# Another order for the loads and the preparations ahead of the block loop of a four-layer conditional kernel

**Trace summary.** How to read it: one execution, slowest core, us unless ns; L and a number is a source line. 1 busy time by engine, 2 the same in 40 slices (tenths; PEclk the granted TensorE clock), 3 DMA queues, 4 the chain that set the end, 5 groups by cost and what they waited for, 6 DMA issues and landing times.

```text
span 281.3 us, 13447 instructions
## 1 busy us (share of the span) xinstructions
PE 246.4 (88%) x5226; PEld 182.1 (65%) x5226; DVE 201.8 (72%) x397; ACT 132.0 (47%) x221; POOL 105.1 (37%) x203
## 2 busy tenths in 40 slices
PE   0089899868799699999999999999999998999975
PEld 0054644445677588778777877787778767668854
DVE  2982989699579685989598869877996898360031
ACT  3041075344439252856284619462935492535031
POOL 6050674317421442254225422643264316410350
PEclk9999999999999799999999999999999999999979
DMA  5979824378667723776377547745774885177311
GB/s 154 366 147 230 169 77 135 103 246 222 203 171 235 238 77 86 224 220 184 114 218 216 161 128 224 214 143 154 221 216 135 229 242 152 42 227 233 107 40 40
DMA packets 35953, 48.80 MB, mean 174 GB/s; under 512 B 11201, under 2 KB 16065, under 8 KB 35794
## 3 DMA queue, kind: packets, MB, share of 16 engines
q1 hardware_dynamic: 35922, 48.38, 60.5%
HBM read 44.17 MB, written 4.19 MB: 172 GB/s over the span
## 4 chain that ended last, share of the span: by engine, by line
PE 73%; DVE 8%; SPq 6%; issue 6%; DMA 5%; ACT 1%; POOL 0%; DVEq 0%
PE pB L709 9%; PE pB L742 8%; PE pB L660 7%; PE pB L664 6%; PE pB L661 6%; PE pX L635 5%; PE pV L650 4%; DMA ffn_s<-ffn_w_dram 4%; PE pB L777 3%; PE pX L602 3%; PE pB L778 3%; PE pV L656 3%; PE pX L660 3%; PE pV L622 3%; SPq L272 3%
## 5 line engine op out<-in xcount | busy, mean ns | idle before, releaser
L368 POOL COPY rw<-e3t_s 128x128 f32 x128 | 38.6, 302 | 51.4 <-issue 41.8
L342 POOL TENSOR_TENSOR sc<-sc,rmax 128x512 f32<-128x512 f32 x32 | 33.6, 1049 | 58.4 <-DVE rmax L1056 58.3
L742 PE MATMUL pB<-rw,hT 128*32 128x128 f32 x960 | 33.2, 279 | 2.1 <-issue 1.7
L461 ACT ACTIVATE ex<-sc 128x512 f32<-128x512 f32 x32 | 20.1, 628 | 21.8 <-POOL sc L342 21.7
L742 PEld LDWEIGHTS pB<-rw,hT 128*32 128x32 f32 x960 | 25.3, 111 | 7.6 <-issue 7.6
L709 PE MATMUL pB<-rw,hT 128*32 128x128 f32 x896 | 27.6, 274 | 1.6 <-issue 1.6
L465 ACT ACTIVATE hT<-pB 128x512 f32<-128x512 f32 x28 | 16.7, 595 | 19.7 <-PE pB L664 19.6
L709 PEld LDWEIGHTS pB<-rw,hT 128*32 128x32 f32 x896 | 23.8, 110 | 3.1 <-issue 2.6
L1046 DVE TENSOR_SCALAR kb<-pX,bqk,cols_s 128x512 f32<-128x512 f32 x32 | 24.2, 800 | 0.7 <-PE pX L664 0.7
L660 PE MATMUL pB<-x_h,ffn_h 128*128 128x512 f32 x50 | 21.5, 430 | 3.4 <-DVE x_h L1107 2.4
L1062 DVE STREAM_TRANSPOSE pt<-ex 128x512 f32<-128x512 f32 x32 | 22.3, 697 | 2.2 <-ACT ex L461 2.2
(11 more groups left out here) (185 smaller groups left out, 514.7 us busy)
## 6 DMA issues: line engine op xcount, KB each, us to landing
rw<-w_d SPq DMA_DIRECT2D x128, 256.0 KB, 3.0
rw<-fc2t_dram SPq DMA_DIRECT2D x4, 768.0 KB, 13.8
xT<-xt_dram SPq DMA_DIRECT2D x8, 256.0 KB, 2.8
xN<-xn_dram SPq DMA_DIRECT2D x8, 256.0 KB, 2.6
w_d<-rw SPq DMA_DIRECT2D x4, 512.0 KB, 3.2
out_dram<-o_s SPq DMA_DIRECT2D x7, 256.0 KB, 2.7
e3t_s<-e3t_dram SPq DMA_DIRECT2D x1, 1024.0 KB, 12.0
ffn_s<-ffn_w_dram SPq DMA_DIRECT2D x1, 896.0 KB, 11.0
```

Source lines behind the costliest of these rows:

```text
L342: pool.tensor_tensor(sc[:, g % 2, :, :], sc[:, g % 2, :, :], rmax[:, g % 2, :].unsqueeze(2).to_broadcast([P, H, S]), ALU.subtract).then_in ...
L368: pool.tensor_copy(rw[:, r, :, SHARED:D], e3t_s[:, bass.ds(e, 1), :, :].rearrange("p o c n -> p (o c) n"))\
L742: last = mm(ps[S * q:S * q + S, P * g:P * g + P], hT[:, c, tok], rw[:, Q4 * g + q, c, :], start=(c == 0), stop=(c == FC - 1))
```

**Starting point.**

- median of 3 runs: 282.57 us
- profiled execution: 283.04 us
- its span: 281.3 us
- granted TensorE clock, mean: 0.988
- PE busy: 246.4 us (88%)
- DVE busy: 201.8 us (72%)
- ACT busy: 132.0 us (47%)
- POOL busy: 105.1 us (37%)
- DMA queue q1: 48.38 MB, 60.5% of 16 engines
- `rw<-w_d`: 128 issues of 256 KB
- `rw<-fc2t_dram`: 4 issues of 768 KB
- `e3t_s<-e3t_dram`: 1 issue of 1024 KB

**Computes.**

```python
x = x + L0(x, types)        # tanh(x W1 + b1) v -> masked softmax -> pooled / count
x = x + L1(x, u_prev, idx)  # 16 heads of 8; sparse (by table of indices) or dense bias, by lam
# L2: per sequence, with the common low-rank factors and the expert's own
hidden_i = x @ wi.T + 2 * (x @ common_wi_a.T) @ common_wi_b.T + expert_lora(x, ids2, wi_a, wi_b)
hidden_o = relu(hidden_i) @ wo.T + 2 * (... common_wo ...) + expert_lora(relu(hidden_i), ids2, wo_a, wo_b)
# L3: gelu(x fc1 + b); 96 output channels shared (fc2_w), 32 from experts_w[ids3]
```

**Patch.** ScalarE issues the loads of `xT` of block 0, W1, `b1v` and the rank factors; SyncE the others, in a new order. Each load has its own semaphore. The load of `e3t` comes behind `xN` and `xT` of block 1, `xT` of block 2 and the four loads of `fc2t` behind the 16 fetches of block 0's matrices. The ids and the strength of the bias (14 small steps) go from VectorE to GpSimd, as do the sums of wi and wo with their common products, which ScalarE now evacuates. The shared part of a combined matrix, before one f32 product with the identity, becomes two f32r products (high and low part of wo). PE runs the scorer, the common products and pooling ahead of turning the factors; the bias of blocks 2 to 7 is computed by GpSimd in step 1, that of block 1 by VectorE. GpSimd's wait for `ld_rw` at the head of step 1 is not touched, and `N_RW` stays 5.

```diff
         def _(sp):
-            sp.dma_start(ints_s[:, :], ints).then_inc(ld_small, 16)
-            sp.dma_start(bools_s[:, :], bools).then_inc(ld_small, 16)
-            sp.dma_start(cols_s[:, :], cols).then_inc(ld_small, 16)
-            for k, of in ((slice(0, TH * A0), slice(0, TH * A0)), (slice(TH * A0, P), slice(0, A0))):
-                sp.dma_start(b1v_s[k, :], cols[of, C_B1:C_V + S]).then_inc(ld_small, 16)
+            sp.dma_start(ints_s[:, :], ints).then_inc(ld_ints, 16)
+            sp.dma_start(cols_s[:, :], cols).then_inc(ld_cols, 16)
+            sp.dma_start(bools_s[:, :], bools).then_inc(ld_bools, 16)
...
             sp.sem_inc(st_out, 16)
-            load_xT(0)
-            for dst, src in ((attn_s, attn_w), (rank_s, rank_w)):
-                sp.dma_start(dst[:, :], src).then_inc(ld_attn, 16)
+            sp.dma_start(attn_s[:, A_Q:A_END], attn_w[:, A_Q:A_END]).then_inc(ld_attn, 16)
+            load_xN(0)
             sp.dma_start(ffn_s[:, 0:W_I], ffn_w[:, 0:W_I]).then_inc(ld_ffa, 16)
-            load_xN(0)
             sp.dma_start(ffn_s[:, W_I:W_END], ffn_w[:, W_I:W_END]).then_inc(ld_ffb, 16)
-            sp.dma_start(e3t_s[:, :, :, :], e3t).then_inc(ld_rw, 16)
-            for c in range(FC):
-                sp.dma_start(rw[:, :, c, 0:SHARED],
-                             fc2t[:, c, :].unsqueeze(1).to_broadcast([P, ROWS, SHARED])).then_inc(ld_rw, 16)
             load_xN(1)
             load_xT(1)
+            sp.dma_start(e3t_s[:, :, :, :], e3t).then_inc(ld_rw, 16)
             for c in range(FC):
                 sp.wait_ge(w2_sb, 2 * c + 2)
                 sp.dma_start(w2_d[:, :, D * c:D * c + D].rearrange("e p d -> p e d"),
                              w2_s[:, :, c, :]).then_inc(st_w2, 16)
+            load_xN(2)
             sp.wait_ge(ids_sb, 1)
             sp.wait_ge(st_w2, 16 * FC)
-            load_xN(2)
-            load_xT(2)
             for g in range(G):
                 expert_weights2(0, g)
+            load_xT(2)
+            for c in range(FC):
+                sp.dma_start(rw[:, :, c, 0:SHARED],
+                             fc2t[:, c, :].unsqueeze(1).to_broadcast([P, ROWS, SHARED])).then_inc(ld_rw, 16)
             load_xN(3)
             load_xT(3)
...
         def _(pool):
...
+            prepare_strength()
+            prepare_ids()
             pool.wait_ge(wqk_sb, 1)
             pool.tensor_tensor(wqk_p[1][:, :], attn_s[:, A_Q:A_V], wqk_p[0][:, :], ALU.subtract).then_inc(wqkl_sb, 1)
             spread_factors()
+            pool.wait_ge(ld_ffb, 16)
+            add_product(1, W_O, wo_t)
+            pool.wait_ge(woh_sb, 1)
+            pool.tensor_tensor(wo_p[1][:, :], ffn_s[:, W_O:W_END], wo_p[0][:, :], ALU.subtract).then_inc(wol_sb, 1)
+            add_product(2, W_I, wi_t)
+            subtract_max(0, 0)
+            subtract_max(0, 1)
             weight_lows(0, H_FC1, 1, 0)
             pool.wait_ge(prep, P_BO)
             biased_x1(0)
-            of_sparse, of_dense, both = bias_steps(G, TILES)
...
-            subtract_max(0, 0)
-            subtract_max(0, 1)
-            weight_lows(H_FC1, H_I, 2, W_FC1)
             subtract_max(0, 2)
             subtract_max(0, 3)
-            weight_lows(H_I, H_END, 3, W_I)
+            weight_lows(H_I, H_END, 2, W_I)
+            weight_lows(H_FC1, H_I, 3, W_FC1)
...
                 subtract_max(n, 3)
+                if isinstance(n, int) and n == 1:
+                    bias_rest(2 * G, 5 * G)
+                    bias_rest(5 * G, TILES)
                 expert_weights(n - 1, 4, ROWS)
...
         def _(act):
-            act.wait_ge(ld_small, 16 * N_SMALL)
-
-            act.activation(lam[:, :], cols_s[:, C_U:C_U + TILES], ACT.Exp, scale=-LAM_RATE).then_inc(prep_act, 1)
+            act.dma_start(xT[:, :], xt[0]).then_inc(ld_xT, 16)
+            act.dma_start(attn_s[:, A_W1:A_W1 + A0], attn_w[:, A_W1:A_W1 + A0]).then_inc(ld_w1, 16)
+            for k, of in ((slice(0, TH * A0), slice(0, TH * A0)), (slice(TH * A0, P), slice(0, A0))):
+                act.dma_start(b1v_s[k, :], cols[of, C_B1:C_V + S]).then_inc(ld_b1v, 16)
+            act.dma_start(rank_s[:, :], rank_w).then_inc(ld_rank, 16)
...
+            def expert_part(k):
...
+                mm([pB1, pB2][half][:, :], eoa_t[:, P * c:P * c + P], eob_d[:, H4 * half:H4 * half + H4, :],
+                   start=True, stop=False)
+
+            def shared_part(k):
...
+                for n, w in enumerate(wo_p):
+                    last = mm([pB1, pB2][half][:, :], ident_r[:, :],
+                              w[:, P * c:P * c + P].unsqueeze(1).to_broadcast([P, H4, D]), start=False, stop=n == 1)
+                last.then_inc(w2_ps, 1)
...
-            pe.wait_ge(ld_small, 16 * N_SMALL)
-            pe.wait_ge(ld_attn, 16 * N_ATTN)
+            pe.wait_ge(ld_w1, 16)
             pe.sem_inc(fin_ps, G)
             scorer_in(0)
-            turn_factors()
-            prepare_wo()
             pe.wait_ge(vs_sb, 1 + G)
             scorer_out(0)
+            pe.wait_ge(ld_rank, 16)
+            prepare_wo()
             prepare_wi()
-            expert_wo(0)
-            pe.wait_ge(prep_pool, 1 + Q4)
-            prepare_last_bias()
-            pe.wait_ge(eoa_sb, 1)
             pooling(0)
+            pe.wait_ge(ld_cols, 16)
+            turn_factors()
             pe.wait_ge(wqkl_sb, 1)
             keys(0)
             queries(0)
-            pe.wait_ge(prep, P_BO)
+            expert_part(0)
+            expert_part(1)
+            pe.wait_ge(ld_attn, 16)
             values(0)
-            expert_wo(1)
+            shared_part(0)
+            shared_part(1)
             scores(0, 0)
+            prepare_biases()
             expert_wo(2)
             scores(0, 1)
+            pe.wait_ge(prep, P_BO)
             scorer_in(1)
             expert_wo(3)
```

More of the change, by code:

```diff
@@ L101, in cond_resid_kernel @@
         oh_e = sb("oh_e", [P, E2])
+        ident_r = sb("ident_r", [P, P], F32R)
         intf = sb("intf", [P, I_END])
@@ L112, in cond_resid_kernel @@
         ntab = sb("ntab", [P, S])
+        off = sb("off", [P, S])
         lam = sb("lam", [P, TILES])
@@ L159, in cond_resid_kernel @@
         eoa_t = x3b
+        wo_p = x3p
+        wi_t, wo_t = x3T, x2T
         hT = sb("hT", [P, FC, TOK])
@@ L168, in cond_resid_kernel @@
         o_s = sb("o_s", [P, G, D])
+        itmp = o_s[:, :, :].rearrange("p g d -> p (g d)")[:, 0:B]
         pX = ctx.enter_context(nc.psum_tensor("pX", [P, 2048], F32))
@@ L183, in cond_resid_kernel @@
         score_cols = pX[:, :].rearrange("p (h w) -> p h w", w=P)[:, :, 0:S]
-        ld_small, ld_attn, ld_rw = sem("ld_small"), sem("ld_attn"), sem("ld_rw")
+        ld_ints, ld_cols, ld_bools, ld_b1v = sem("ld_ints"), sem("ld_cols"), sem("ld_bools"), sem("ld_b1v")
+        ld_w1, ld_attn, ld_rank, ld_rw = sem("ld_w1"), sem("ld_attn"), sem("ld_rank"), sem("ld_rw")
         ld_ffa, ld_ffb = sem("ld_ffa"), sem("ld_ffb")
@@ L191, in cond_resid_kernel @@
         w_high, w_low = sem("w_high"), sem("w_low")
+        tmp_sb, sum_sb, ident_sb = sem("tmp_sb"), sem("sum_sb"), sem("ident_sb")
+        woh_sb, wol_sb = sem("woh_sb"), sem("wol_sb")
+        pprep = sem("pprep")
         bias_sb = sem("bias_sb")
@@ L226, in at, with bias_steps @@
             eng.wait_ge(s, value)
-        N_SMALL, N_ATTN, N_RW = 5, 2, 1 + FC
+        N_RW = 1 + FC
         PREP_VEC = [0]
-        def bias_steps(first, last):
+        PREP_POOL = [0]
+        def bias_steps(first, last, temp=None):
             n = last - first
@@ L239, in by_tile @@
                 return x[:, first:last].unsqueeze(2).to_broadcast([P, n, S])
-            b, t = bias[:, first:last, :], btmp[:, first:last, :]
+            b, t = bias[:, first:last, :], btmp[:, 0:n, :] if temp is None else temp
             return ((b, by_token(ltab), by_tile(sparse), ALU.mult),
-                    (t, by_token(ntab), by_tile(dense), ALU.mult), (b, b, t, ALU.add))
+                    (t, by_token(off), by_tile(dense), ALU.mult), (b, b, t, ALU.add))
         block = ctx.enter_context(nc.Block())
@@ L329, in _ @@
                 pool.memset(vb[S * q:S * q + S, :, :, q, DH:DH + 1], 1.0).then_inc(prep_pool, 1)
-            pool.wait_ge(ld_small, 16 * N_SMALL)
+            pool.wait_ge(ld_b1v, 32)
             pool.wait_ge(vs_sb, 1)
@@ L335, in _ @@
                 pool.tensor_copy(vspread[k, g, :], b1v_s[k, 1:1 + S]).then_inc(vs_sb, 1)
+            pool.wait_ge(ld_cols, 16)
             for hg in range(HG):
@@ L338, in _, with step, wrap @@
                 pool.tensor_copy(bqk[k, :], cols_s[k, C_BQ + hg:C_BK + hg + 1:HG]).then_inc(bqk_sb, 1)
+            def step(ins):
+                PREP_POOL[0] += 1
+                ins.then_inc(pprep, 1)
+                pool.wait_ge(pprep, PREP_POOL[0])
+            def wrap(col, n):
+                x = intf[:, col:col + B]
+                step(pool.tensor_scalar(itmp, x, 0.0, float(n), ALU.is_lt, ALU.mult))
+                step(pool.tensor_tensor(x, x, itmp, ALU.add))
```

(206 more changed lines are left out.)

3 lines of the change are left out of this document (removed).

**Effect.** The kernel now needs 8.9% more time.

The changed kernel takes 307.05 us (median of 10 runs, 305.02 to 309.88) against 282.15 us for the kernel before beside it: 24.9 us slower, ratio 1.0891 with a 95% interval of 1.0847 to 1.0935. Ratios leave out the slower executions of each kernel, so they can differ a little from the quotient of the two medians. The profiled execution of the changed kernel took 309.05 us, 2.0 us above the median, and spans 307.2 us. PE is busy for 247.0 us in it, before for 246.4 us: what grew is its idle time.

What follows compares the result with a forecast made beforehand. Ahead of the loop, one load queue and then PE bound the kernel; behind that, GpSimd's wait for fc2t decides. The sum was 282.6 + 13 - 2 = 293.6 us, predicted as 293.5 us, range 286 to 299 us.

Steps and rivals of the forecast that it cites:

- Main cause of the loss: GpSimd's first subtraction of step 1 waits for fc2t, now queued behind the 16 fetches: near 75.5 us, 13 us later than before.
- the stall would be passed on whole: Step 1: the 13 us delay counts in full, as scores, exponentials and block 0's hidden layer all follow the subtraction.
- The length of the wait: From the fetches' start to GpSimd's first subtraction of step 1: fetches 17.4 us, fc2t 14.2 us, with xT of block 2 33 us.
- Where the wait begins: End of the preparation: the fetches of block 0's matrices should begin near 42.5 us, against 56.59 us before.
- The first scores: PE in the preparation: first scores near 24 us instead of 35.63 us, thanks to a second load queue.
- 11.02 us wait for the factors: PE ahead of the first scores: with a second queue, the scorer and common products run during this wait.
- these moved steps beside the path: Steps moved to or from GpSimd and VectorE: said to lie beside the forecast sum, with no time given them.
- From the first scores to the fetches: Preparation, PE working almost without a gap: 21 us before, less 2.4 us for the identity products.
- cheaper identity products: Combined matrices on PE: 0.86 us a half becomes two f32r products of about half that, six halves, 2.4 us less.
- The recovery of 1 to 2 us behind the wait: Behind the wait for fc2t: 1 to 2 us returns, since block 0's matrices have all landed by then.
- The other side: Preparation ends much earlier or fc2t streams beside the fetches: wait over by 60 us, kernel about 279 us; faster by over 0.2%: 0.09.

**Why the prediction was wrong.**

The direction and the mechanism of the loss were right, and the time was outside the range: 293.5 us (286 to 299) was forecast and 307.05 us measured.

**Main cause of the loss: right.** The loads of fc2t (3.1 MB) and of xT of block 2 were put behind the 16 fetches of block 0's expert matrices, in the same queue. PE's scorer for block 2 needs that xT, and GpSimd may not make its first subtraction of step 1 before fc2t has landed. In the changed kernel that subtraction comes at 86.82 us instead of 62.55 us, and the kernel is 24.9 us slower. With these two loads alone put back ahead of the fetches, and everything else of the change kept, the kernel took 287.03 us beside 285.37 us for the kernel before (ratio 1.0064, 1.0002 to 1.0126). With these two loads alone moved in the kernel before, it took 313.62 us in one run, 28.2 us more. Either load alone behind the fetches is enough for most of the loss: with only fc2t put back the kernel took 304.57 us, with only xT put back 309.58 us, in one run each beside the same 285.37 us. That the stall would be passed on whole was right too: the subtraction is 24.3 us later and the kernel 24.9 us slower.

**The length of the wait: right.** 17.4 us of fetches, 14.2 us of fc2t and about 1 us of xT between them were summed to 33 us from the start of the fetches to the first subtraction. It was 86.82 - 53.39 = 33.4 us: 17.5 us to the issue of xT, 0.5 us more to that of fc2t, and 15.4 us until GpSimd began. In the five kernels with fc2t behind the fetches it was 30.0 to 37.1 us. The fetches took 17.2 to 17.8 us in each, fc2t 12.7 to 19.4 us, so the rate of fc2t isn't as fixed as the sum took it, and part of the close hit is luck. Whether the bytes set the pace of the fetches isn't shown: the chain of waits goes through SyncE's reading of an id and issuing of a fetch, 1.09 us for each, with a DMA share of 0.82, and the share rose to 1.07 when fc2t followed.

**Where the wait begins: wrong, and this is the step that failed.** The start of the fetches was put at 42.5 us; it was 53.39 us, 10.9 us later, which is most of the miss of 13.6 us. Two terms were mis-sized. Rows of the timeline for the first, of the kernel before and then of the changed one:

```profile
13.46 0.65 PE L582 MATMUL pX<-xT,attn_s 128*32 128x128 f32 x8 [13.46 <-DMA rank_s<-rank_w_dram]
```

```profile
13.54 2.07 PE L830 MATMUL pB<-rank_s 16*128 16x128 f32 x8 [4.78 <-DMA rank_s<-rank_w_dram]
...
20.29 1.65 DVE L1114 TENSOR_TENSOR lowp_l<-x1T,lowp_h 128x512 fp32r<-128x512 f32 x1
...
28.76 0.50 PE L713 MATMUL pX<-kb,qs 32*32 32x128 f32 x32
```

- The first scores were put at 24 us and came at 28.76 us. The prediction assumed that the scorer and the common products run during an 11.02 us wait for the factors. That row is the load of `ffn_s`, the feed-forward weights; the low-rank factors of the products are `rank_s`, and in both kernels they landed at 13.5 us. The scorer did run in the wait, but the second queue did not bring the rank factors earlier, so PE stood 4.8 us ahead of the products. With that load split into 16 rows and one row, the products started at 8.54 us, and the scores at 26.83 us. That explains 1.9 us; the rest was not isolated, and the trace points to GpSimd. Its small steps for ids and strength (14 on VectorE, 15 on GpSimd) took from 8.57 to 17.3 us, and the low parts of the key weights stand behind them in its queue. The prediction called these moved steps beside the path. They are on it as soon as the factors are early: PE then waits 3.77 us for them. Another moved step, the addition for wo, ran beside VectorE: the VectorE subtraction at 20.29 us took 1.65 us beside its 1.46 us, and 0.69 us in the kernel before and in the kernel with the split load, where GpSimd ran no addition at that time.
- From the first scores to the fetches the prediction took 18.5 us, the 21 us of before less 2.4 us for cheaper identity products. It was 24.6 us. The f32r products are cheaper (two at about 0.23 us take the place of 0.86 us), but PE lost its gapless stretch: ahead of the last combined matrix stand 5.6 us of waits, for ScalarE's evacuations and tanh and for VectorE's scores and results, where before there was no wait. On ScalarE the copies of the first combined matrices stand behind 2.59 us of values and in front of a 1.28 us table load; on GpSimd a 1.55 us subtraction of weights and a 1.09 us addition stand between two subtractions of maxima. Taking a saving from a stretch whose other engines were also given work was the mistake: the saving is only there while PE stays the slowest. Which of the moved steps causes which wait is read from the traces; no run takes one of them back.

**The recovery of 1 to 2 us behind the wait: not seen, small.** From the first subtraction of step 1 to the end the span is 307.2 - 86.82 = 220.4 us, before 281.3 - 62.55 = 218.75 us: 1.6 us longer and not shorter. As the two profiled executions lie 2.0 and 0.9 us above the medians of their kernels, a slip of 1 us may be chance. PE ran nothing from 57 to 74.6 us; the granted clock fell during that stop to 0.50, the lower of its two levels (1.2 GHz), and stayed there until about 94 us, although PE was busy for 4.5 us of the 5 from 75 to 80 us. At that level matmuls of 512 columns follow each other at 0.43 us in place of 0.23 us. The Trainium skill, in "TensorE: Matmul & The Clock Gate", Part 1: The HAM clock gate, says that an idle PE falls to 1.2 GHz; the trace agrees, with 0.50 granted from 65 to 70 us, where PE is busy for 0.00 us. VectorE also got masks and counts, 2.1 us, in step 1. No run tells the two apart, and none shows the recovery.

**The other side** (the wait ends by 60 us and the kernel takes 279 us) needed the fetches to start near 26.6 us (60 - 33.4), 30 us earlier than before, or fc2t to stream beside them; they started 3.2 us earlier, and the first load of fc2t was issued at 71.37 us, behind all 16.

**What to carry to other kernels.**

Before a load is moved behind others in a queue, find the first wait for it in every engine's program, and add up the bytes that now stand ahead of it: here two loads that had stood ahead of the fetches were put behind 4.2 MB of them, and that made up all but about 1.8 us of a loss of 24.9 us. When work ahead of a loop is brought forward, ask for each input when it lands, the smallest ones too (a second queue did not bring the rank factors in before 13.5 us), and for each helper engine what stands in its queue in front of the step that the main engine needs. A saving counted on one engine holds only while no other engine in the stretch becomes the slower one.

**What the runs showed of the hardware.**

The load of the rank factors, 93.5 KB in 17 rows, was as slow as the largest of the early loads: issued at 2.65 us, it landed at 13.5 us, and the two loads of the feed-forward weights (896 and 512 KB) at 13.7 and 14.8 us. From 11 to 13 us the DMA share was 0.06 at 26 GB/s, about one engine of 16. Issued as the very first load, it held up the others: the inputs of the scorer came at 9.43 us in place of 5.54 us. Split into 16 rows and one row, with the same bytes, the DMA engines were empty from 11 to 14 us, the feed-forward weights landed at 10.0 and 11.3 us, and the products started 5.0 us earlier. The Trainium skill, in "DMA: Bandwidth & Descriptors", Why a DMA increments its semaphore by 16 and not by 1, says that a copy is spread over the largest number of engines up to 16 that divides the slowest dimension of its two sides; by that, 17 rows get one engine and 16 rows all 16. The share of 0.06, and its vanishing after the split, agree.

In the preparation the column of the granted clock shows 1.00 while f32r matmuls of 512 columns follow each other at 0.43 us (at 22.8 us in the changed kernel), as they do at a granted 0.50 later, and at about 0.23 us from 28 us on. In that early stretch the spacing of the matmuls tells the speed, and the column doesn't.
